# Values quantised and turned beside the routing, with norms and pair sums on GpSimd; the query bias as a one-row matmul, query rows copied on GpSimd, the scaling folded

## The edit

In the routing block GpSimd takes over the norm of each tile and the sums of the pairs, and VectorE takes the largest of a tile's sums one tile later. The values are loaded there, reduced and scaled on VectorE, rounded on GpSimd, turned on TensorE beside the second half of the tiles, kept by ScalarE, and stored in DRAM; the query block loads them ready. In the query block the bias is a matmul of a row of ones with the bias row into the accumulation, VectorE reads the projection from PSUM, GpSimd makes the threefold copy, and the factor 0.25 goes from the weights to the factor of the scores. The clearing of the value tiles, the scaling of the output projection and the load of the later queries move to other places. The core of the diff:

```diff
+            def norm(i):
+                if i >= 4:
+                    pool.wait_ge(s["transposed"], tiles_done + i - 3)
+                nc.gpsimd.tensor_scalar(xn[:, i % 4, :], resid[:, i, :], mv[:, i, 0:1], work[:, 2, i:i + 1],
+                                        ALU.subtract, ALU.mult).then_inc(s["normed"], 1)
+
+            def pair_sums(i):
+
+                pool.wait_ge(s["scores_used"], i + 1)
+                pair = top_v[:, i % 2, :, :].rearrange("p (h z) k -> p h z k", z=2)
+                nc.gpsimd.tensor_tensor(sums[:, i % 2, :, :, :],
+                                        pair[:, :, 0, :].unsqueeze(3).to_broadcast([P, PK_HEADS, PK_TOP, PK_TOP]),
+                                        pair[:, :, 1, :].unsqueeze(2).to_broadcast([P, PK_HEADS, PK_TOP, PK_TOP]), ALU.add).then_inc(s["paired"], 1)
+
+            def round_values(c):
+                pool.wait_ge(s["v_scaled"], 1)
+                link(nc.gpsimd.tensor_scalar(v_raw[:, c, :], v_raw[:, c, :], v_scale[:, c, 2:3], ROUND, ALU.mult, ALU.add))
+
+            def keep_integers(c):
+                nc.gpsimd.tensor_scalar(v_int[:, c, :], v_raw[:, c, :], ROUND, None, ALU.subtract).then_inc(s["v_ready"], 1)
+
+            pool.wait_ge(s["rstd_ready"], 1)
+            for i in range(2):
+                norm(i)
+            for i in range(TILES):
+                if i + 2 < TILES:
+                    norm(i + 2)
+                pair_sums(i)
+                if V_SCALED_AT <= i < V_SCALED_AT + CH:
+                    round_values(i - V_SCALED_AT)
+                elif V_SCALED_AT + CH <= i < V_SCALED_AT + 2 * CH:
+                    keep_integers(i - V_SCALED_AT - CH)
...
+            def keep_values(v):
+                act.wait_ge(s["v_tr"], v + 1)
+                nc.scalar.activation(v_turned[:, v, :], psD[:, v % 2, 0:P].bitcast(BF16), ACT.Copy).then_inc(s["v_back"], 1)
+
             for i in range(TILES):
                 act.wait_ge(s["transposed"], tiles_done + i + 1)
                 nc.scalar.activation(xnT[:, :, i * P:(i + 1) * P],
                                      psT[:, i % 2, 0:DIM].rearrange("p (c t) -> p c t", c=CH),
                                      ACT.Copy).then_inc(s["evacuated"], 1)
+                if i >= V_TURNED_AT + 2:
+                    for v in range(2 * (i - V_TURNED_AT - 2), 2 * (i - V_TURNED_AT - 1)):
+                        keep_values(v)
+            for v in range(TILES - 4, TILES):
+                keep_values(v)
...
-            norm_statistics(nc, dve, link, stats, mv, work, s["var"], s["std"], layer)
-            for i in range(2):
-                norm_tile(nc, dve, i, resid, xn, mv, work, s["normed"], s["transposed"], tiles_done)
-            for i in range(TILES):
-                if i + 2 < TILES:
-                    norm_tile(nc, dve, i + 2, resid, xn, mv, work, s["normed"], s["transposed"], tiles_done)
+            norm_statistics(nc, dve, link, stats, mv, work, s["var"], s["std"], layer, s["rstd_ready"])
...
+            def largest_pairs(i):
+                dve.wait_ge(s["paired"], i + 1)
+                flat = sums[:, i % 2, :, :, :].rearrange("p h a b -> p h (a b)")
                 for h in range(PK_HEADS):
                     last = nc.vector.max(best[:, i, h, :], flat[:, h, :])
                 link(last)
                 for h in range(PK_HEADS):
                     last = nc.vector.max_index(best_i[:, i, h, :], best[:, i, h, :], flat[:, h, :])
+                return last
+
+            def value_scales():
+                dve.wait_ge(g["v_in"], 16)
+                for c in range(CH):
+                    last = nc.vector.tensor_reduce(v_scale[:, c, 0:1], v_raw[:, c, :], AX.X, ALU.max, apply_absolute_value=True)
                 link(last)
+                link(nc.vector.tensor_scalar(v_scale[:, :, 1], v_scale[:, :, 0], 1.0 / 127.0, 1e-8, ALU.mult, ALU.max))
+                nc.vector.reciprocal(v_scale[:, :, 2], v_scale[:, :, 1]).then_inc(s["v_scaled"], 1)
+
+            for i in range(TILES):
+                largest_keys(i)
+                if i:
+                    largest_pairs(i - 1)
+                if i == V_SCALED_AT - 1:
+                    value_scales()
+            link(largest_pairs(TILES - 1))
...
+            def turn_values(v):
+                if v == 0:
+                    pe.wait_ge(s["v_ready"], CH)
+                    pe.wait_ge(s["tables"], 1)
+                if v >= 2:
+                    pe.wait_ge(s["v_back"], v - 1)
+                for c in range(CH):
+                    last = nc.tensor.transpose(psD[:, v % 2, 0:P].bitcast(BF16)[:, c * P:(c + 1) * P],
+                                               v_pairs[:, c, v // 2, :, v % 2] if v < 2 * PAIRED else v_int[:, c, v * P:(v + 1) * P],
+                                               v_identb[:, :])
+                last.then_inc(s["v_tr"], 1)
...
-            sp.dma_start(bq[:, :], g["bq_d"].to_broadcast([P, DIM])).then_inc(s["w_in"], 16)
-            sp.dma_start(vT[:, :, :], g["values_d"].rearrange("(c p) t -> p c t", p=P)).then_inc(s["v_in"], 16)
+            sp.dma_start(bq[:, :], g["bq_d"]).then_inc(s["w_in"], 16)
+            sp.dma_start(values[:, :, :, :].rearrange("p c z d -> p (c z d)"), g["turned_d"]).then_inc(g["v_in"], 16)
...
+            link(nc.gpsimd.memset(vh[:, :, :, :, :, :], 0.0))
+            pool.wait_ge(s["consts"], 1)
+            for i in range(TILES):
+                pool.wait_ge(s["quantised"], i + 1)
+                if i >= 2:
+                    pool.wait_ge(s["rows_tr"], i - 1)
+                nc.gpsimd.tensor_copy(qrows[:, i % 2, :, 0:K3].rearrange("p h (j d) -> p h j d", j=3),
+                                      q_int[:, i % 2, :, :].unsqueeze(2).to_broadcast([P, HEADS, 3, HD])).then_inc(s["q_rows"], 1)
...
-            act.wait_ge(s["w_in"], 32)
-            nc.scalar.activation(wq[:, :, :], wq[:, :, :], ACT.Copy, scale=0.25).then_inc(s["w_scaled"], 1)
-            nc.scalar.activation(bq[:, :], bq[:, :], ACT.Copy, scale=0.25).then_inc(s["w_scaled"], 1)
...
                 u = i % 2
-                t = q_row[:, u, :, :]
+                row_of = psQ[:, u, 0:DIM].rearrange("p (h d) -> p h d", d=HD)
+                m = amax[:, u, :, :]
+                scale = q_scale[:, i, :]
                 dve.wait_ge(s["projected"], i + 1)
-                if i == 0:
-                    dve.wait_ge(s["w_scaled"], 2)
-                link(nc.vector.tensor_tensor(t.rearrange("p h d -> p (h d)"), psQ[:, u, 0:DIM], bq[:, :], ALU.add))
-                m = amax[:, u, :, :]
-                link(nc.vector.tensor_reduce(m[:, 0, :], t, AX.X, ALU.max, apply_absolute_value=True))
-                scale = q_scale[:, i, :]
-                link(nc.vector.tensor_scalar(scale, m[:, 0, :], 1.0 / 127.0, 1e-8, ALU.mult, ALU.max))
+                link(nc.vector.tensor_reduce(m[:, 0, :], row_of, AX.X, ALU.max, apply_absolute_value=True))
+                link(nc.vector.tensor_scalar(scale, m[:, 0, :], 1.0 / 127.0, 4e-8, ALU.mult, ALU.max))
                 link(nc.vector.reciprocal(m[:, 1, :], scale))
                 if i >= 2:
-
                     dve.wait_ge(s["q_rows"], i - 1)
-                nc.vector.tensor_tensor(q_int[:, u, :, :], t, m[:, 1, :].unsqueeze(2).to_broadcast([P, HEADS, HD]), ALU.mult).then_inc(s["quantised"], 1)
-                if i >= TILES // 2:
-                    for v in (2 * i - TILES, 2 * i - TILES + 1):
-                        dve.wait_ge(s["v_tr"], v + 1)
-                        nc.vector.tensor_copy(values[:, v // 2, v % 2, :], psV[:, v % 2, 0:P].bitcast(BF16)).then_inc(s["v_back"], 1)
+                nc.vector.tensor_tensor(q_int[:, u, :, :], row_of, m[:, 1, :].unsqueeze(2).to_broadcast([P, HEADS, HD]), ALU.mult).then_inc(s["quantised"], 1)
...
             def project(i):
-                pe.wait_ge(s["evacuated"], tiles_done + i + 1)
+                if i == 0:
+                    pe.wait_ge(s["w_in"], 32)
+                    pe.wait_ge(s["consts"], 1)
                 if i >= 2:
                     pe.wait_ge(s["quantised"], i - 1)
+                nc.tensor.matmul(psQ[:, i % 2, 0:DIM], one_row[:, :], bq[:, :], start=True, stop=False)
+                pe.wait_ge(s["evacuated"], tiles_done + i + 1)
                 for k in range(CH):
-                    last = nc.tensor.matmul(psQ[:, i % 2, 0:DIM], xnT[:, k, i * P:(i + 1) * P], wq[:, k, :], start=(k == 0), stop=(k == CH - 1))
+                    last = nc.tensor.matmul(psQ[:, i % 2, 0:DIM], xnT[:, k, i * P:(i + 1) * P], wq[:, k, :], start=False, stop=(k == CH - 1))
                 last.then_inc(s["projected"], 1)
...
+                nc.gpsimd.tensor_scalar(sq[:, q, :, :], q_scale[:, :, pair * 2:pair * 2 + 2], -0.25, None, ALU.mult).then_inc(s["scale_ready"], 1)
                 nc.gpsimd.tensor_copy(vh[:, q, :, :, :, 0:HD], values[:, :, :, pair * 2 * HD:(pair + 1) * 2 * HD]
                                       .rearrange("p c z (u d) -> p c z u d", u=2)).then_inc(s["v_loaded"], 1)
```

(85 more changed lines are left out.)

50 lines of the change are left out of this document (11 added, 39 removed).

## What the kernel has to compute

```python
def _L0_ffn_ref(x, Wq, keys, e_down, e_up):          # routing: two top-k, sums of pairs, top-k of the sums
    q = (x @ Wq).reshape(b, t, H, 2, DK)
    ...
    s1, i1 = jax.lax.top_k(sim1, K)
    s2, i2 = jax.lax.top_k(sim2, K)
    all_scores = (s1[..., :, None] + s2[..., None, :]).reshape(b, t, H, K * K)
    final_scores, pk_idx = jax.lax.top_k(all_scores, K)
    ...
def _L1_xattn_ref(x, cond, Wq, bq, Wkv, bkv, Wp, bp):
    q = (x @ Wq + bq).reshape(1, B * N, H, hd)
    kv = (cond @ Wkv + bkv).reshape(1, -1, 2, H, hd)
    k, v = (kv[:, :, 0], kv[:, :, 1])
    ...
    q = _fq_sym(q * scale, axis=-1)                  # scale = 0.25; rounded to 127 steps of the row's largest
    k = _fq_sym(k, axis=-1)
    v = _fq_sym(v, axis=2)                           # one scale for each column, over all tokens
    attn = jax.nn.softmax(jnp.einsum('bhqd,bhkd->bhqk', q, k), axis=-1)
    attn = _fq_unsigned(attn, axis=-1)
    out = jnp.einsum('bhqk,bhkd->bhqd', attn, v)
    ...
x = x + _L0_ffn_ref(_layernorm(x), ...)
x = x + _L1_xattn_ref(_layernorm(x), ctx_2048, ...)
```

## The kernel as it stood

| what | value |
|---|---|
| time, median of 3 runs | 1842.8 us (1841.77 to 1843.31) |
| the profiled execution: its own time, its span | 1839.56 us, 1837.8 us |
| TensorE busy | 1490.9 us (81%) |
| VectorE busy | 1334.0 us (73%) |
| ScalarE busy | 864.5 us (47%) |
| GpSimd busy | 359.6 us (20%) |

### Its profile

How to read it: one execution, slowest core, us unless ns; L and a number is a source line. 1 busy time by engine, 2 the same in 40 slices (tenths; PEclk the granted TensorE clock), 3 DMA queues, 4 the chain that set the end, 5 groups by cost and what they waited for, 6 DMA issues and landing times. The chain is left out here.

```text
span 1837.8 us, 34712 instructions
## 1 busy us (share of the span) xinstructions
PE 1490.9 (81%) x11492; PEld 989.4 (54%) x11492; DVE 1334.0 (73%) x2992; ACT 864.5 (47%) x1383; POOL 359.6 (20%) x595
## 2 busy tenths in 40 slices
PE   3476988999755888888788878886999499999990
PEld 2232366767633455555455545555655377777770
DVE  7889778787866999999899989996461133333336
ACT  5300211121026899999889889990211122222220
POOL 0000023232301311111111111110037433333330
PEclk9699989999987999999999999998799799999995
DMA  3120199000034999999999999993022499999987
GB/s 114 62 76 0 41 328 56 19 12 18 19 92 106 170 172 187 181 192 174 168 180 181 185 154 191 173 174 74 8 84 93 155 299 294 302 297 297 298 260 237
DMA packets 564782, 281.49 MB, mean 153 GB/s; under 512 B 469489, under 2 KB 540034, under 8 KB 563490
## 3 DMA queue, kind: packets, MB, share of 16 engines
q1 hardware_dynamic: 536722, 248.73, 62.8%
q0 software_dynamic: 8976, 24.65, 3.5%
q10 hardware_dynamic: 18944, 6.29, 1.6%
HBM read 120.48 MB, written 58.32 MB: 97 GB/s over the span
## 5 line engine op out<-in xcount | busy, mean ns | idle before, releaser
L1177 DVE TENSOR_SCALAR_CACHE_REDUCE c_scores<-c_psS,c_sq 128x1024 f32<-128x1024 f32 x256 | 313.1, 1278 | 24.2 <-PE c_psS L1016 13.0
L1177 DVE TENSOR_SCALAR_CACHE_REDUCE ctxT<-c_psS,c_sq 128x1024 f32<-128x1024 f32 x256 | 314.2, 1279 | 5.6 <-PE c_psS L1016 4.2
L1016 PE MATMUL c_psS<-c_kh,c_qh 48*128 48x512 bf16 x1024 | 201.6, 396 | 117.0 <-DVE c_scores L1177 57.8
L1145 ACT ACTIVATE c_counts<-c_scores,c_row 128x2048 int16<-128x2048 f32 x128 | 255.6, 1997 | 21.0 <-DMA c_countsD<-c_counts 15.6
L1145 ACT ACTIVATE c_counts<-ctxT,c_row 128x2048 int16<-128x2048 f32 x128 | 255.6, 1997 | 12.0 <-DMA c_countsD<-c_counts 10.4
L1041 PE MATMUL c_psO<-c_countsD,c_vh 128*32 128x128 f16 x3072 | 215.7, 220 | 0.0
L1733 DVE TENSOR_TENSOR d_b_hidden<-d_b_gate,d_psH 128x128 f32<-128x128 f32 x123 | 35.4, 288 | 236.6 <-ACT d_b_gate L1712 236.6
L1669 PE MATMUL d_psH<-d_colsT,d_wide 128*128 128x128 f32 x1476 | 184.9, 275 | 0.0
L1041 PEld LDWEIGHTS c_psO<-c_countsD,c_vh 128*32 128x32 f16 x3072 | 184.8, 97 | 0.0
L1076 POOL TENSOR_SCALAR c_row<-c_row 128x1 f32<-128x1 f32 x256 | 73.9, 289 | 555.2 <-DVE c_scores L1177 283.2
L1669 PEld LDWEIGHTS d_psH<-d_colsT,d_wide 128*128 128x128 f32 x1476 | 172.9, 188 | 0.6 <-issue 0.3
(11 more groups left out here) (244 smaller groups left out, 2286.3 us busy)
## 6 DMA issues: line engine op xcount, KB each, us to landing
d_wide<-in_wide_d SPq DMA_DIRECT2D x123, 496.0 KB, 3.8
d_rows_in<-sorted_x SPq DMA_DIRECT2D x123, 130.0 KB, 4.4
sorted_x<-zeros SPq DMA_DIRECT2D x1, 15744.0 KB, 59.6
ctxT<-sorted_y SPq DMA_DIRECT2D x16, 512.0 KB, 4.7
d_rest<-in_rest_d SPq DMA_DIRECT2D x123, 48.0 KB, 3.7
c_qh<-c_qT SPq DMA_DIRECT2D x14, 384.0 KB, 5.1
keys<-pk_packed ACTq DMA_DIRECT2D x16, 256.0 KB, 3.0
c_qT<-c_staged SPq DMA_DIRECT2D x16, 256.0 KB, 2.9
```

Source lines behind the costliest of these rows:

```text
L1016: nc.tensor.matmul(psS[:, half, r * BLK:(r + 1) * BLK], qh[rows, q, u, i * P:(i + 1) * P], kh[rows, q, u, half * BLK:(half + 1) * BLK], st ...
L1145: nc.scalar.activation(counts[:, j % RING, :], score_row(j), ACT.Exp, bias=row[:, j % RING, 2:3], scale=-1.0, accum_out=sums[:, q, place:p ...
L1177: nc.vector.tensor_scalar(score_row(j)[:, half * HALFW:(half + 1) * HALFW], psS[:, half, :], sq[:, q, 1, i, u:u + 1], None, ALU.mult, ALU. ...
```

## Timing with the edit

The edit hardly moved the run time (-0.43%).

The kernel after takes 1832.66 us (median of 5 runs, 1831.16 to 1835.35) against 1841.77 us before on the same chip. The ratio is 0.9957, with a 95% interval of 0.9941 to 0.9973: faster by about 9 us, less than half of the 21 us that were forecast. The profiled execution after has a span of 1829.4 us, against 1837.8 us before.

A forecast was written before the change was run, and what follows sets the result against it. VectorE was taken to bound the routing block and the scores, no one engine the query block, with TensorE its new limit. Gains of 6 + 7.6 + 2.5 + 5, about 21 us, gave 1821.5 us, range 1813 to 1830.

The forecast's parts named there:

- the one on the routing block: Routing block: about 12.5 us leaves VectorE, 4.6 us of reductions and half a microsecond of small steps arrive; 6 us gain.
- the strongest way to a slower kernel: Routing and query blocks: GpSimd and VectorE slow each other on shared SBUF; with slow TensorE, near 1848 us; chance slower 0.02.
- Its three terms: Query block: 7.6 us from an earlier first tile, 2.5 us from the pace, 5 us behind the last tile.
- The start: Query block: without the values' load and reduction, the first tile begins near 523.5 instead of 531.1 us, 7.6 us sooner.
- The pace: Query block, 15 tiles at 2.9 us each: TensorE becomes the limit near 2.75 us a tile, gaining 2 to 3 us.
- the prediction's way to a slower kernel: Query block: TensorE, with turns and one-row matmuls at a low clock, paces 4 us a tile; near 1848 us, chance slower 0.02.
- The tail: Behind the last query tile: VectorE's 11.0 us wait for score factors shrinks by 5 us, with the factor coming first.
- The experts: Expert part of the kernel: claimed to be untouched, with no term in the sum.

## Review

### Why the prediction was wrong

The forecast was 1821.5 us, faster by 21 us; the kernel took 1832.66 us, faster by 9 us. The direction was right and the size was not. In the profiled spans about 12.7 us of the gain are missing: 9.2 us in the routing block, 3.7 us behind the last score tile and 1.2 us in the query block, with 1.5 us more than forecast elsewhere.

The step that failed is the one on the routing block, where the norms, the pair sums and the rounding of the values went to GpSimd. It said that the rounding "goes to GpSimd, which has over 5 us for each tile there and is idle now", and put the block at 6 us less. Measured, the block went from 129.0 to 132.2 us, 3.2 us more. This is the main cause of the small gain: four roundings of 1.97 and 5.37 us stand in GpSimd's queue ahead of the norms, each of which also takes 1.22 us there in place of 0.41 us. TensorE turns a tile only after its norm, so the turn, the scores and VectorE's work on them came late. VectorE's waits in the block went from 6.5 to 19.2 us. Those 12.7 us, and 4.9 us for the reductions of the values with their small steps, are more than the 14.7 us that VectorE was rid of (6.18 us for a steady tile before, 5.26 us after, 16 tiles). With the four roundings moved to VectorE and nothing else touched, the waits fell to 9.2 us, the block to 127.0 us and the kernel to 0.9923 of the time before, against 0.9957. Of the 5.2 us that the block gained by it, 4.7 us lie where the first rounding of 5.37 us had stood, and the other 0.6 us ahead of it. The prediction compared the engine's sum of work with its free time; it had to compare the longest instruction ahead of a norm with the slack of that norm.

TensorE's added turns of the values were not to blame: they were all in that kernel too. Order alone has a part. With each norm issued one tile earlier and no work moved, the block took 127.8 us; the kernel's ratio of 0.9949 is not clear of the change's 0.9957.

A part of VectorE's waits is the clock. Where TensorE had stood still for 8.23 and 7.65 us, its granted clock was at half, 0.50 of full speed, and the scores of a tile took 6.03 and 5.65 us in place of 3.60 us. That makes up to 4.5 of the added 12.7 us, an estimate. The prediction had a low clock only in the query block.

The prediction named the SBUF path that GpSimd and VectorE share only as the strongest way to a slower kernel, as two engines that slow each other. What the runs showed is that one holds the other. With the norms back on VectorE beside GpSimd's roundings, a norm of 0.40 us took 4.97 us and ended 0.15 us after the rounding; the block took 136.2 us and the whole gain was gone (0.9996 of before). With norms and pair sums both back it was 0.9986. So beside roundings on GpSimd it was better to have the norms and sums there too, and better still to have the roundings on VectorE. Norms, sums and roundings all on VectorE was not tried.

The query block was forecast 15.1 us shorter and became 13.9 us shorter. Its three terms were each off, and that the sum came near is luck. The start was to gain 7.6 us, because VectorE would no longer wait for the values and reduce them, and it gained 3.7 us. The step missed the next wait: in the trace before, the first projection ended only at 526.7 us, so without the values VectorE's first tile, at 531.1 us then, could come 4.4 us sooner and not 7.6 us. The change then put a one-row matmul of 1.22 us ahead of that projection. A small step on the statistics was held for 2.72 us in place of 0.84 us while GpSimd cleared one more tile. From 519 to 543 us the granted clock was 0.51 of full speed, the lower level of 1.2 GHz (0.67 from 517 to 543 us before); a projection took 2.08 us and a bias row 1.22 us there, against 1.13 and 0.69 us from 543 us on, where the clock was 1.00. The pace was to be 2.75 us a tile and to gain 2.5 us. It gained 2.9 us over 15 tiles (43.6 to 40.6 us, 2.71 us each), but no tile ran at that pace: the first four steps took 3.3 to 4.4 us at the low clock, and the others 2.36 us with TensorE as the limit, the last 2.13 us. So the prediction's way to a slower kernel, a query block at about 4 us a tile under a low clock, was real for four steps. The tail was to gain 5 us and gained 7.2 us: from the last tile's first operation to the first score tile it fell from 13.3 to 6.0 us, 5.0 us of it up to the block's end and 2.3 us behind it, where VectorE had waited for its score factors.

The experts were called untouched. In the profile after, all that follows the last score tile takes 604.7 us in place of 601.0 us, and the loop over the sorted rows, from its first load to its last, 335.7 in place of 332.3 us. Five other kernels built from the change show 604.2 to 604.7 us as well. The additional DRAM tensor alone leaves the kernel before at 600.9 us. Most of the loss lies at the start of the loop: 21 of its 123 loads took 35.4 us in place of 32.9 us (35.0 to 35.6 us in the five others), and the granted clock stayed at half until 9.0 us after the first load in place of 5.3 us (7.9 to 9.1 us in the five others). Why the clock rises later there stays open; each of the profiles is one execution.

### What to carry to other kernels

An idle engine that serves its instructions in order is not free for long work if it also feeds a chain: set the longest instruction in its queue against the slack of the shortest link behind it, and issue the link first. Look at which engines touch SBUF at the same time before a step goes to GpSimd, as an instruction there can hold a short one of VectorE until it ends. When a wait is to go, look for the one that would have ended next, and price the gain only up to it. A block that starts after a pause of TensorE is to be priced at the clock that its first tiles get.

### What the runs showed of the hardware that was not expected

- GpSimd rounded 128x2048 values in f32 with a multiplication and an addition in 1.97 us, but took 5.37 us for one operation on as many values with bf16 as output, by subtraction and by addition alike. VectorE took 1.27 and 1.21 us for the two.
- A VectorE operation on 128x16 values took 2.72 us and ended with GpSimd's clearings, 1.79 us each, in the timeline of the kernel after:

```profile
519.87 1.79 POOL L901 MEMSET c_qrows<- 128x2048 bf16 x1
520.73 2.72 DVE L70 TENSOR_SCALAR work<-mv 128x16 f32<-128x16 f32 x1
521.62 1.79 POOL L903 MEMSET c_vh<- 128x2048 f16 x1
```

- The largest-of-eight operations of VectorE kept their length beside GpSimd's rounding of 5.37 us: 0.28 us for those that read PSUM, 0.21 us for those that read the pair sums in SBUF.
- It goes the other way, too. With the roundings on VectorE, a norm on GpSimd that takes 1.22 us alone took 2.16 us. VectorE's rounding began 0.64 us behind it and kept its 1.27 us:

```profile
130.38 2.16 POOL L426 TENSOR_SCALAR xn<-resid,mv,work 128x256 f32<-128x256 f32 x1
131.02 1.27 DVE L516 TENSOR_SCALAR pk_v_raw<-pk_v_raw,v_scale 128x2048 f32<-128x2048 f32 x1
```

- The bias as a matmul with one row in place of 128 was not cheaper for it: 0.69 us at the full clock for its two passes of 256 columns, against 1.13 us for the four passes of a projection.
